# A fused two-layer block on one core: the order of the first loads, products and splits

**Profile.** How to read it: one execution, slowest core, us unless ns; L and a number is a source line. 1 busy time by engine, 2 the same in 40 slices (tenths; PEclk the granted TensorE clock), 3 DMA queues, 4 the chain that set the end, 5 groups by cost and what they waited for, 6 DMA issues and landing times.

```text
span 688.8 us, 15941 instructions
## 1 busy us (share of the span) xinstructions
PE 579.3 (84%) x4775; PEld 355.8 (52%) x4781; DVE 524.2 (76%) x1168; ACT 405.9 (59%) x824; POOL 311.0 (45%) x408
## 2 busy tenths in 40 slices
PE   1469899898989988667775999899799999999994
PEld 1224344343434333234444999789455556777653
DVE  2697799898989998889997589788764446666656
ACT  1326777777877777587995333465443236666621
POOL 2855777777767752432222012135507632444410
PEclk9977999999999999878998899999899999999998
DMA  9634566666656661229931012112133223434356
GB/s 316 200 100 117 169 181 199 199 188 180 186 168 195 183 212 56 77 78 421 207 103 31 16 55 70 46 46 78 47 107 109 87 86 86 125 111 125 100 171 227
DMA packets 78753, 93.99 MB, mean 136 GB/s; under 512 B 14338, under 2 KB 66050, under 8 KB 78050
## 3 DMA queue, kind: packets, MB, share of 16 engines
q1 hardware_dynamic: 68050, 70.14, 34.1%
q0 software_dynamic: 10320, 22.01, 10.0%
q10 hardware_dynamic: 320, 1.05, 0.4%
HBM read 53.21 MB, written 40.78 MB: 136 GB/s over the span
## 4 chain that ended last, share of the span: by engine, by line
PE 40%; issue 17%; DVE 13%; POOL 12%; DMA 9%; ACT 6%; SPq 1%; POOLq 1%; DVEq 0%; ACTq 0%
PE pair L1580 5%; PE pair L1410 5%; PE pair L1531 4%; PE pair L1516 4%; PE bank L1604 4%; PE bank L1516 3%; DVE nmax L1692 3%; DMA first_arena<-qk_scratch 2%; POOL third_arena L725 2%; PE pair L1436 2%; PE pair L1567 2%; PE bank L1421 2%; POOL fourth_arena L724 2%; POOL fourth_arena L726 2%; DMA o_scratch<-first_arena 2%
## 5 line engine op out<-in xcount | busy, mean ns | idle before, releaser
L913 ACT ACTIVATE first_arena<-pair 128x512 f32<-128x512 f32 x256 | 138.1, 592 | 45.8 <-PE pair L1202 44.2
L1692 DVE TENSOR_REDUCE nmax<-pair 128x4 f32<-128x1024 f32 x128 | 152.1, 1206 | 16.8 <-PE pair L1210 16.1
L1202 PE MATMUL pair<-first_arena 64*128 64x256 bf16 x512 | 87.9, 279 | 13.8 <-DVE nmax L1692 6.4
L1210 PE MATMUL pair<-first_arena 64*128 64x256 bf16 x512 | 86.2, 285 | 6.0 <-DMA first_arena<-qk_scratch 5.0
L1252 PE MATMUL bank<-first_arena 128*32 128x256 f32 x1024 | 83.6, 400 | 6.8 <-ACT first_arena L920 6.3
L1202 PEld LDWEIGHTS pair<-first_arena 64*128 64x128 bf16 x512 | 34.5, 95 | 68.6 <-ACT first_arena L913 27.0
L864 POOL DMA_INDIRECT y_scratch<-first_arena x39 | 37.5, 961 | 62.6 <-DVE first_arena L2277 62.3
L1107 ACT ACTIVATE third_arena<-pair,wsc 128x512 f32<-128x512 f32 (+1 forms) x24 | 16.4, 686 | 54.6 <-PE pair L1516 54.5
L821 POOL TENSOR_TENSOR rstdd<-vard,half_pow 128x1 f32<-128x1 f32 x16 | 8.7, 544 | 79.8 <-DVE vard L2066 79.8
L1580 PE MATMUL pair<-second_arena,first_arena 128*128 x234 | 42.0, 314 | 0.7 <-ACT first_arena L1128 0.7
L1252 PEld LDWEIGHTS bank<-first_arena 128*32 128x32 f32 x1024 | 21.4, 109 | 39.8 <-issue 38.0
(11 more groups left out here) (239 smaller groups left out, 1442.5 us busy)
## 6 DMA issues: line engine op xcount, KB each, us to landing
first_arena<-qk_scratch SPq DMA_DIRECT2D x16, 1024.0 KB, 5.4
qk_scratch<-third_arena SPq DMA_DIRECT2D x64, 192.0 KB, 3.2
o_scratch<-first_arena POOLq DMA_DIRECT2D x16, 512.0 KB, 3.2
first_arena<-sort_scratch SPq DMA_DIRECT2D x39, 130.0 KB, 2.2
sort_scratch<-zrow SPq DMA_DIRECT2D x1, 4992.0 KB, 41.3
first_arena<-in_wgu SPq DMA_DIRECT2D x1, 4224.0 KB
fourth_arena<-o_scratch POOLq DMA_DIRECT2D x32, 128.0 KB, 3.9
first_arena<-y_scratch SPq DMA_DIRECT2D x4, 1024.0 KB, 5.9
```

What stands on the lines that cost most here:

```text
L913: nc.scalar.activation(pT[:, h % 8, :], psST[h % 2][:, :], ACT.Exp, scale=float(HD) ** -0.5).then_inc(s_exp, 1)
L1202: return nc.tensor.matmul(psST[hf][:, c * D:c * D + D], stk[rows, at.four, 1, s, c * P:c * P + P], stk[rows, at.four, 0, s, :], start=True ...
L1210: return nc.tensor.matmul(psS[s % 2][:, hf * 512 + j * D:hf * 512 + j * D + D], stk[rows, at.four, 0, h, c * P:c * P + P], stk[rows, at.fo ...
L1692: nc.vector.tensor_reduce(nmax[:, at.odd, i, c, :, 2 * j:2 * j + 2], psS[n % 2][:, :].rearrange("p (f h m) -> p f h m", f=2, h=2), AX.X, A ...
```

**Old kernel.**

| | before |
|---|---|
| median of 3 runs | 689.95 us (687.2 to 695.82) |
| profiled execution: own time / span | 690.56 us / 688.8 us |
| mean granted TensorE clock | 0.954 |
| busy share: PE, DVE, ACT, POOL | 84%, 76%, 59%, 45% |
| statistics of one batch on VectorE (L1643) | 401 ns |
| turning k on VectorE (L1682), one of two | 473 ns |
| cast to three copies on VectorE (L1797) / on GpSimd (L725) | 953 ns / 824 ns |
| sums of the weights' magnitudes on ScalarE (L902, L905) | 1,907 ns and 1,912 ns |

**Task.**

```python
x = x + tanh(g_xattn[0]) * L0_xattn(layernorm(x), ctx, ctx, encoding, Wq, bq, Wk, bk, Wv, bv, Wm, bm)
x = x + tanh(g_ffn[0])   * L0_ffn(layernorm(x), w1, w2)          # ternary weights, int8 activations
x = x + tanh(g_xattn[1]) * L1_xattn(layernorm(x), mask, ctx, ctx, wq, wk, wv, wo)
x = x + tanh(g_ffn[1])   * L1_ffn(layernorm(x), gate_w, w_gate, w_up, w_down, ...)   # 8 experts, top 2

def L0_xattn(query, key, value, encoding, ...):                  # 16 heads of 8, 256 tokens
    q = rope(encoding, proj(Wq, bq, query))                      # t * enc[0] + rotate_half(t) * enc[1]
    k = rope(encoding, proj(Wk, bk, key))
    v = proj(Wv, bv, value)
    prob = softmax(einsum('bdhn,bdhm->bhnm', q, k) / sqrt(8))
    x = einsum('bhnm,bdhm->bdhn', prob, v)
    return einsum('oi,bin->bon', Wm, x) + bm[None, :, None]
```

**Modification.** The sync queue loads batch 0 of x alone first, then only what the first products need; the identity and the gates come after the contexts. The statistics and the power for batch 0 are done alone. TensorE multiplies k of batch 0 first, in bank 7, and q in bank 6. VectorE turns both and splits q; GpSimd splits k. The tanh of the gates and the bias product are done after the weights w1 and w2 have landed. A GpSimd power for batches 1 to 3 stands between the one for batch 0 and the first split. The counts that are waited for change to match.

```diff
@@ -406,7 +406,7 @@
         s_prep = sem("prepared_by_vector")
         s_pool0 = sem("prepared_by_gpsimd")
         s_act0 = sem("prepared_by_scalar")
-        s_bm = sem("bias_product_done")
+        s_x0 = sem("first_x_loaded")
         s_dve = sem("vector_step")
         s_pool = sem("gpsimd_step")
         s_xn = sem("xn_ready")
@@ -445,7 +445,7 @@
 
         block = ctx.enter_context(nc.Block())
 
-        CONST_DMAS = 6
+        CONST_DMAS, LATE_DMAS = 3, 5
 
         PB_EARLY, PB_LATE = 2, 4
         RT_CHOSEN, RT_GAP, RT_TABLE, RT_POSITIONS = 1, 2, 3, 4
@@ -525,9 +525,9 @@
 
         @block.sync
         def _(sp):
-            def load_x(g):
-                sp.dma_start(x_all[:, 4 * g:4 * g + 4, :],
-                             a["x"][4 * g:4 * g + 4].rearrange("b s d -> s b d")).then_inc(s_x[g], 16)
+            def load_x(first, last, loaded):
+                sp.dma_start(x_all[:, first:last, :],
+                             a["x"][first:last].rearrange("b s d -> s b d")).then_inc(loaded, 16)
 
             def load_ctx(at):
                 if at.rep >= 4:
@@ -536,17 +536,19 @@
                 sp.dma_start(ctx_in[:, at.four, :], a["ctx"][bass.ds(at.b, 1)]
                              .rearrange("b s d -> (b s) d")).then_inc(s_ctx[at.four], 16)
 
-            load_x(0)
+            load_x(0, 1, s_x0)
+            sp.dma_start(wA[:, :, :], a["wA"]).then_inc(s_cst, 16)
+            load_ctx(four_at(0))
+            sp.dma_start(rot[:, :, :], a["rot"]).then_inc(s_cst, 16)
             sp.dma_start(smallA[:, :], a["smallA"]).then_inc(s_cst, 16)
-            sp.dma_start(wA[:, :, :], a["wA"]).then_inc(s_cst, 16)
-            sp.dma_start(rot[:, :, :], a["rot"]).then_inc(s_cst, 16)
-            sp.dma_start(ident[:, :], a["ident"]).then_inc(s_cst, 16)
-            sp.dma_start(gates[:, 0:2], a["g_xattn"].partition_broadcast(P)).then_inc(s_cst, 16)
-            sp.dma_start(gates[:, 2:4], a["g_ffn"].partition_broadcast(P)).then_inc(s_cst, 16)
-            for b in range(4):
+            load_x(1, 4, s_x[0])
+            for b in range(1, 4):
                 load_ctx(four_at(b))
+            sp.dma_start(ident[:, :], a["ident"]).then_inc(s_wB, 16)
+            sp.dma_start(gates[:, 0:2], a["g_xattn"].partition_broadcast(P)).then_inc(s_wB, 16)
+            sp.dma_start(gates[:, 2:4], a["g_ffn"].partition_broadcast(P)).then_inc(s_wB, 16)
             for g in range(1, 4):
-                load_x(g)
+                load_x(4 * g, 4 * g + 4, s_x[g])
             sp.dma_start(w1, a["w1"]).then_inc(s_wB, 16)
             sp.dma_start(w2, a["w2"]).then_inc(s_wB, 16)
 
@@ -597,8 +599,8 @@
                 if three.real():
                     write_parts(three, 0)
 
+            write_parts(four_at(0), 1)
             write_parts(four_at(0), 0)
-            write_parts(four_at(0), 1)
             load_stack(four_at(0))
             write_parts(four_at(1), 0)
             step(four_at(-1))
@@ -700,7 +702,8 @@
                 nc.gpsimd.tensor_tensor(rstd[:, batches], rstd[:, batches], half_pow[:, 0:n],
                                         ALU.pow).then_inc(s_pool0, 1)
 
-            power_of_variance(slice(0, 4), 1)
+            power_of_variance(slice(0, 1), 1)
+            power_of_variance(slice(1, 4), 4)
 
             def split(at, w, used, ready, written):
 
@@ -708,7 +711,7 @@
                 if at.rep >= 2:
                     pool.wait_ge(written[at.odd], at.half * 32)
 
-                base = at.count(9, 5 * w - 4) if at.rep >= 1 else 0
+                base = at.count(9, 5 * w - 5) if at.rep >= 1 else 0
                 def done(ins, k):
                     ins.then_inc(s_pool, 1)
                     pool.wait_ge(s_pool, base + k)
@@ -778,10 +781,11 @@
                 if three.real():
                     split(three, 1, s_ku, s_kp, s_kw)
 
-            split(four_at(0), 0, s_qu, s_qp, s_qw)
+            split(four_at(0), 1, s_ku, s_kp, s_kw)
+            pool.wait_ge(s_prep, 2)
             split(four_at(1), 0, s_qu, s_qp, s_qw)
             split(four_at(1), 1, s_ku, s_kp, s_kw)
-            power_of_variance(slice(4, B), 5)
+            power_of_variance(slice(4, B), 7)
             step(four_at(-1))
             in_fours(pool, step, 0, B, 4, 4)
             write_o(four_at(B - 1))
@@ -871,13 +875,11 @@
                 act.dma_start(qk_scr[u][:, LOW:HIGH, :].rearrange("w r n -> r w n"), 
                               a["pad"].bitcast(BF16))\
                    .then_inc(s_pad, 16)
-            act.wait_ge(s_cst, 16 * CONST_DMAS)
-            nc.scalar.activation(tg[:, :], gates[:, :], ACT.Tanh).then_inc(s_act0, 1)
             def normalise(at):
                 if at.rep >= 2:
                     act.wait_ge(s_q, at.count(1, -1))
                 if at.rep == 4:
-                    act.wait_ge(s_prep, 6)
+                    act.wait_ge(s_prep, 9)
                 nc.scalar.activation(
                     xn[:, at.odd, :], x_all[:, bass.ds(at.b, 1), :].rearrange("p b d -> p (b d)"),
                     ACT.Identity, bias=nmr[:, bass.ds(at.b, 1)], scale=rstd[:, bass.ds(at.b, 1)])\
@@ -892,13 +894,14 @@
                                                ACT.Identity, bias=smallA[:, i:i + 1])
                 ins.then_inc(s_qu, 1)
 
-            act.wait_ge(s_prep, 4)
+            act.wait_ge(s_prep, 3)
             normalise(four_at(0))
+            act.wait_ge(s_prep, 5)
             normalise(four_at(1))
-            take_q(four_at(0))
             take_q(four_at(1))
 
-            act.wait_ge(s_wB, 32)
+            act.wait_ge(s_wB, 16 * LATE_DMAS)
+            nc.scalar.activation(tg[:, :], gates[:, :], ACT.Tanh).then_inc(s_act0, 1)
             nc.scalar.activation(h2[:, :, :], w1[:, :, :], ACT.Abs, accum_out=wsum[:, 0:1])\
               .then_inc(s_act0, 1)
             act.wait_ge(s_act0, 2)
@@ -1160,16 +1163,11 @@
         @block.tensor
         def _(pe):
             pe.wait_ge(s_cst, 16 * CONST_DMAS)
-            pe.wait_ge(s_prep, 2)
-
-            nc.tensor.matmul(psM[:, 0:1], wA[:, 5, :], smallA[:, 6:7], start=True, stop=True)\
-              .then_inc(s_bm, 1)
-            pe.wait_ge(s_prep, 3)
-
-            def project_q(at):
+
+            def project_q(at, out):
                 pe.wait_ge(s_xn, at.count(1, 1))
                 for w in range(2):
-                    ins = nc.tensor.matmul(psM[:, w * D:w * D + D], wA[:, w, :], xn[:, at.odd, :],
+                    ins = nc.tensor.matmul(out[:, w * D:w * D + D], wA[:, w, :], xn[:, at.odd, :],
                                            start=True, stop=True)
                 ins.then_inc(s_q, 1)
 
@@ -1290,7 +1288,7 @@
                         project_v(nxt)
                     if slot == 3 and three.real():
                         pe.wait_ge(s_vu, nxt.count(1, 1))
-                        project_q(three)
+                        project_q(three, psM)
                     if slot == 4:
                         if old.real() and at.real():
                             if three.real():
@@ -1313,15 +1311,16 @@
                         some_values(at, slot)
 
 
-            project_q(four_at(0))
-            pe.wait_ge(s_qu, 1)
             project_k(four_at(0))
+            project_q(four_at(0), psYB)
             pe.wait_ge(s_ku, 1)
-            project_q(four_at(1))
+            project_q(four_at(1), psM)
             pe.wait_ge(s_qu, 2)
             project_k(four_at(1))
             pe.wait_ge(s_act0, 3)
-            nc.tensor.matmul(psYB[:, 0:2], onesf[:, :], wsum[:, :], start=True, stop=True)\
+            pe.wait_ge(s_prep, 6)
+            nc.tensor.matmul(psYB[:, 0:2], onesf[:, :], wsum[:, :], start=True, stop=True)
+            nc.tensor.matmul(psYB[:, 2:3], wA[:, 5, :], smallA[:, 6:7], start=True, stop=True)\
               .then_inc(s_ws, 1)
             step(four_at(-1))
             in_fours(pe, step, 0, B + 1, 4, 4)
@@ -1638,7 +1637,9 @@
         @block.vector
         def _(dve):
             def statistics_of_input(b):
-                if b % 4 == 0:
+                if b == 0:
+                    dve.wait_ge(s_x0, 16)
+                elif b == 1 or b % 4 == 0:
                     dve.wait_ge(s_x[b // 4], 16)
                 nc.vector.bn_stats(bnst[:, b % 2, :], x_all[:, b, :]).then_inc(s_dve, 1)
                 dve.wait_ge(s_dve, 2 * b + 1)
@@ -1650,21 +1651,11 @@
                   .then_inc(s_prep, 1)
 
             n = 2 * B
-            for b in range(4):
-                statistics_of_input(b)
-            add_eps(slice(0, 4))
+            statistics_of_input(0)
+            add_eps(slice(0, 1))
             dve.wait_ge(s_cst, 16 * CONST_DMAS)
-            dve.wait_ge(s_act0, 1)
-
-            nc.vector.tensor_scalar(rot[:, 1, :], rot[:, 1, :], smallA[:, 4:5], None, ALU.mult)
-            nc.vector.tensor_copy(identb[:, :], ident[:, :])
-            nc.vector.tensor_scalar(wA[:, 5, :], wA[:, 5, :], tg[:, 0:1], None, ALU.mult)\
```

(68 more changed lines are left out.)

**Predicted.** One serial prologue chain, no engine's throughput, was taken as the bound: k split 4.8 us earlier, part given back to queued writes, first scores at about 28.7 instead of 32.60, 3.9 us saved, giving 686.3 us, range 682.5 to 690.5.

**After the run.** Faster: a run takes 0.63% less time than it did.

The changed kernel takes 687.20 us (median of 20 runs, 680.54 to 696.06) beside 690.09 us for the kernel before (20 runs, 686.47 to 697.12): 2.9 us between the medians. The ratio goes by the fast runs alone, without the changed kernel's two slow ones (691.22 and 696.06 us): it is 0.9937, 95% interval 0.9913 to 0.996, or 4.3 us saved (690.09 x 0.0063), 2.8 to 6.0 by the interval. It is a small gain, clear of noise.

What follows compares the result with a forecast made beforehand.

Steps and rivals of the forecast that it cites:

- The gain shows whole at the end, and nothing behind the first scores is touched.: Prologue to end: first scores at about 28.7 instead of 32.60 us, 3.9 us saved, carried whole as VectorE's later work is unchanged.
- The constants are complete at about 8 us.: Prologue, before the first product: without gates, tanh and bias product ahead, the wait until 10.63 us becomes about 8.
- GpSimd's power for batches 1 to 3 stands ahead of the split of k, which ends at 17.3.: Prologue, GpSimd: variances near 12 us, power 1.06, split 4.19, so k is split at about 17.3, 4.8 us earlier than 22.12.
- q's parts are ready a little before k's.: Prologue, batch 0: q, split on VectorE, is ready a little before k, split on GpSimd at about 17.3 us.
- The writes queue behind w1, w2 and x and land at about 23.6, so that part of the gain is given back.: Scratch writes: issued from 17.3 us behind loads streaming until about 20, they land near 23.6 instead of 27.46.
- VectorE is done at about 28 us, just in time.: Prologue, VectorE: late tanh, statistics and weight means done at about 28 us, before the first scores at about 28.7.
- The rival: the late gates hold VectorE past 33 us, 692 us.: Prologue: writes wait out all weight loads and VectorE, held by late gates and tanh, reaches maxima after 33 us: 692 us.

**Why the time came out as predicted.**

The main cause of the measured gain: the prologue is one serial chain up to the first maxima of batch 0, the change starts those maxima 3.77 us earlier (29.54 instead of 33.31 us), and what is won there carries whole to the end, as far as the noise lets one see. VectorE is busy almost without a gap from the first maxima on (19.5 of the next 19.6 us in both kernels). The measured gain is 2.9 us between the medians and 4.3 us (2.8 to 6.0) by the ratio. With TensorE's first product held back until w1 and w2 had landed, the maxima came 12.1 us later and the kernel took 12.2 us more (10 to 18 by the ratios).

Where the 3.77 us come from, by undoing one part at a time: with the gates' loads, tanh and bias product put back ahead of the products the maxima came 2.62 us later (ratio to the kernel before 0.9991, interval 0.9959 to 1.0023); with q multiplied before k, 2.74 us later; with batches 1 to 3 of x loaded ahead of the constants, 1.26 us later; with the splits on the engines of before, about 0.8 us later. The last three are from one trace each. The four sum to 7.4 us, twice the gain. Each part stands in the same chain, and the change also brought a cost of its own, so that none is a share of the whole: k's product starts 7.40 us earlier (9.17 instead of 16.57), but its parts are only 4.42 us earlier (18.45 instead of 22.87) and q's 3.40 us (18.72 instead of 22.12).

Point by point:

- *The gain shows whole at the end, and nothing behind the first scores is touched.* Right. 3.9 us were predicted, 3.77 measured at the maxima and 2.9 to 4.3 in the time (between the medians and by the ratio). The median before, 689.95 us, less 3.9 is 686.05 and not the 686.3 of the forecast; that quarter of a microsecond is not explained and changes nothing.
- *The constants are complete at about 8 us.* This term was 1.2 us too small: they were complete at 9.17, and in the kernels with the same order of loads at 9.0 to 9.7. The sum was bytes by rate: 0.9 MB of constants and 1 MB of pads at 330 to 400 GB/s are 5 to 6 us, and with the 1.8 us in which nothing is delivered (two slices of 0.9 us at 0 GB/s in the kernel before) nearly 8, though the prediction does not name that start. It left no room for the loads issued behind the constants, which share the DMA engines. The rates of the changed kernel from 0 to 36 us, in slices of 0.9 us, start at 252 and 282 GB/s and add up to 2.35 MB by 9.0 us, 0.4 MB more than constants and pads:

```profile
GB/s 0 8 252 282 348 356 358 378 294 336 372 203 269 381 378 360 389 431 410 437 410 382 302 267 270 216 1 46 200 414 400 342 200 48 201 192 5 23 118 410
```

  A transfer also has a time of its own: the first 128 KB of x, at the head of its queue, were issued at 0.74 us and used at 3.14. For transfers issued by GpSimd the Trainium skill, page "DMA: Bandwidth & Descriptors", section "Anatomy of one DMA", puts about 2.0 us of fixed cost beside the time of the bytes; this load is issued by the sync queue, and its 2.4 us from issue to landing are near that.
- *GpSimd's power for batches 1 to 3 stands ahead of the split of k, which ends at 17.3.* The mechanism is right (power at 13.52, split from 14.35). The end came 1.15 us later, at 18.45, nearly all of it from the constants: the variances came at 13.44 instead of about 12, the power took 0.86 us instead of 1.06, and the split itself 4.10 instead of 4.19.
- *q's parts are ready a little before k's.* They were ready 0.3 us after, at 18.72, which cost nothing, as k's two writes are issued first. VectorE's last three steps took 0.69, 0.75 and 0.77 us with GpSimd splitting beside it; with GpSimd's power moved behind its split, and the split thus out of the way, they took 0.47, 0.43 and 0.43.
- *The writes queue behind w1, w2 and x and land at about 23.6, so that part of the gain is given back.* They landed at 23.8, but not for this reason: from the first issue to the stack read it was 5.35 us against 5.38 before, where the prediction had 6.3 (17.3 to 23.6), so the loads cost the writes next to nothing. Nothing was given back there; the parts had simply come 1.2 us later than forecast. Two errors of about a microsecond cancelled, and that the landing was met is luck. The queue was one step away, however: with the power moved behind the split and five more batches of VectorE's statistics done ahead of its wait for the weights the writes were issued at 16.94 and the stack read still waited until 24.30, 7.36 us. The Trainium skill, page "DMA: Bandwidth & Descriptors", section on queues, rings and completion order, says that the descriptors of one queue are consumed in ring order on each DMA engine; a last write of 5.19 us, issued while the weights still landed, against 3.22 us on an idle queue, fits this.
- *VectorE is done at about 28 us, just in time.* It was done at 29.51, 1.5 us later than forecast and exactly when the scores were there. I had taken the end of the full stream of loads, 20 us, for the landing of w1 and w2. They landed at 21.6, and in the kernel before it was already 21.3 (w2 issued at 10.59, landed 10.7 us later). That the parts' writes now share the DMA engines with them costs 0.3 us at most, as with the first product held back, and no write beside them, they landed at 21.32:

```profile
10.59 0.66 SPq L551 DMA_DIRECT2D second_arena<-in_w  x1
```

```profile
10.93 10.39 DMA second_arena<-in_w
```

  The first line is from the kernel before, the second from the one with the product held back. In the changed kernel VectorE waits for these loads before it turns k of batch 1 and does nine batches of statistics, and so the late landing reaches the maxima.
- *The rival: the late gates hold VectorE past 33 us, 692 us.* It did not come about: VectorE was through at 29.51. But nothing was left in reserve either, as the maxima could start at 29.47 to 29.55 by the scores.

A single trace would not have settled this. Between the first maxima and the first product of the third stage the traces took 341.5 us (x loaded first) to 345.1 us (the changed kernel), for the same work, so one trace can hide or fake 3 us. The prologue's own marks hold better: from the start of k's product to the first maxima it is 20.19 to 20.37 us in the changed kernel and in those with the first product, the gates or the loads altered. Only many runs show the end. The first product of stage three, by its line, before and after:

```profile
L1410 PE MATMUL pair<-third_arena,wC x256: 273/275/580, 377.9 to 479.0; 128*128 128x128 f32 x128
```

```profile
L1409 PE MATMUL pair<-third_arena,wC x256: 272/275/582, 374.6 to 475.7; 128*128 128x128 f32 x128
```

What stays open: how much the waits for the queue and for VectorE could give together with GpSimd's power moved, since the loads of w1 and w2 were not moved in any run.

**What to carry to other kernels.**

A prologue that is a serial chain is worth reading step by step: what it loses or saves passes through whole to the end if the engine that takes over from it has no gaps, here 3.77 us at the first maxima and 2.9 to 4.3 us in the time, 12.1 and 12.2 us when the first product was held back. Before pricing such a step, look for what else is in order on the same engine behind it: moving one product by 2.9 us moved the statistics, a power and a split on two other engines by 2.7 us. The end of a full stream of loads is not the landing of its last load, which came 1.3 us later here. When several chains end at the same microsecond (here the parts, the load queue and VectorE's late work, all at 29.5), relieving the parts and VectorE together gave nothing while the queue stood; the next saving has to look at all three.

**What the runs showed of the hardware.**

- VectorE's subtraction, cast and subtraction of 256 or 512 numbers a partition took 0.69, 0.75 and 0.77 us while GpSimd ran the same kind of step, and 0.47, 0.43 and 0.43 us when GpSimd was at the end of its split and then at a small power: 0.9 us more for the three. The loads were not the reason: with the first product held back the three took 0.69, 0.74 and 0.77 us while the DMA engines were idle. The Trainium skill, page "GPSIMD Engine Reference", section on specifications, says that GpSimd shares its interfaces to on-chip memory with VectorE, with contention for some VectorE instructions; these rows agree. Putting the two engines side by side on the two halves of this job gave less than the sum of their speeds.
- The same first loads in the same order were complete at 9.01, 9.17, 9.18, 9.65 and 9.66 us in five executions, one each of the kernels with that order. Their arrival alone thus moves the prologue by 0.65 us.
- w2, 1 MB, was the last of the loads and landed at 21.3 us in the kernel before, while the rate of the whole stream had fallen from 428 GB/s at 18 us to 64 in the slice from 19.8 us: the last bytes of a large load come at a low rate. The same holds for the last write of the kernel with the power moved (16 to 66 GB/s from 22.5 to 24.0 us).
- A power on GpSimd took 0.57 us for 1 number a partition, 0.86 for 3, 1.06 for 4 and 2.28 for 12, which is about 0.4 us and 0.16 us for each number. It is not exact: for 3 numbers it took 1.06 us in the kernel with the power moved behind the split.
